# Relative attention: 16-bit score products in three passes, and two alternating banks for all side products

### Which function is being tuned?

```python
q = (h1 @ wq).reshape(b, l, H, DK)
k = (h1 @ wk).reshape(b, l, H, DK)
v = (h1 @ wv).reshape(b, l, H, DV)
qw = jnp.einsum('bihd,hdn->bihn', q, w_pos)
qr = jnp.einsum('bihn,ijn->bhij', qw, basis)
uk = jnp.einsum('hd,bjhd->bhj', u_param, k)[:, :, None, :]
vw = jnp.einsum('hd,hdn->hn', v_param, w_pos)
vr = jnp.einsum('hn,ijn->hij', vw, basis)[None]
bias = (qr + uk + vr) * scale
scores = jnp.einsum('bihd,bjhd->bhij', q, k) * scale + bias
attn = jax.nn.softmax(scores, axis=-1)
out = jnp.einsum('bhij,bjhd->bihd', attn, v)
out = out.reshape(b, l, H * DV) @ wo + bo
```

### What does the change do?

Queries and keys are kept as two float16 parts, a high one written by ScalarE and a low one, the remainder, written by VectorE after it. The score product becomes three float16 products summed in the same bank: high times high, high times low, low times high. The weights' scale of 16 is no longer divided out of queries and keys; the softmax scale and the basis carry it. `psO` is gone and `psA` has two banks. The 19 side products of an image, the two `weighted` among them, take the two banks in turn, and each waits for the reader of the product two places before it.

```diff
-SCALE = 1.0 / 8.0
+SCALE = 1.0 / (8.0 * W_REL * W_REL)
...
-        q = sb("rqT", [128, 2, 2, NQ], F32)
-        kT = sb("rkT", [128, 2, 2, N], F32)
+        q = sb("rqT", [128, 2, 2, 2, NQ], F16)
+        kT = sb("rkT", [128, 2, 2, 2, N], F16)
...
-        psO = ps("rpsO", [128, 512], F32)
-        psA = ps("rpsA", [128, 512], F32)
-        psX = psA[:, :].bitcast(F16)
+        psA = ps("rpsA", [128, 2, 512], F32)
...
+        Q1, K1, V, X, W0, O1, W1, Y, Q0, K0, O0 = 0, 2, 4, 6, 7, 9, 10, 12, 14, 16, 18
+        USES = 19
+        FREED = {Q1: ("q_out", 4, 3), Q1 + 1: ("q_out", 4, 4), K1: ("k_out", 4, 3), K1 + 1: ("k_out", 4, 4), V: ("v_out", 2, 1), V + 1: ("v_out", 2, 2),
+                 X: ("xs_out", 1, 2), W0: ("qw_out", 4, 5), W0 + 1: ("qw_out", 4, 6), O1: ("o_out", 2, 0), W1: ("qw_out", 4, 7), W1 + 1: ("qw_out", 4, 8),
+                 Y: ("y_read", 2, -1), Y + 1: ("y_read", 2, 0), Q0: ("q_out", 4, 5), Q0 + 1: ("q_out", 4, 6), K0: ("k_out", 4, 5), K0 + 1: ("k_out", 4, 6), O0: ("o_out", 2, 1)}
+        def side_bank(use, par):
+            return psA[:, (use + par) % 2, :]
+        def bank_free(pe, use, step):
+            use -= 2
+            for _ in range(2 * USES):
+                if use < 0:
+                    use, step = use + USES, step - 1
...
+                if used(use, step):
+                    name, per, more = FREED[use]
+                    pe.wait_ge(m[name], reached(step * per + more))
+                    return
+                use -= 2
+        PARTS = ((0, 0), (0, 1), (1, 0))
...
-            def queries(b, u, c):
-                project(psA[:, 0:N], QC0 + 128 * (2 * u + c)).then_inc(m["q_ready"], 1)
+            def queries(b, u, c, step, par):
+                use = (Q1 if u else Q0) + c
+                bank_free(pe, use, step)
+                project(side_bank(use, par)[:, 0:N], QC0 + 128 * (2 * u + c)).then_inc(m["q_ready"], 1)
...
-                    for hd in range(2):
-                        h = slice(64 * hd, 64 * hd + 64)
-                        last = nc.tensor.matmul(psS[:, hd, 0:N], q[h, u, c, QT * t:QT * t + QT], kT[h, u, c, :], start=True, stop=True, tile_position=(64 * hd, 0))
+                    for i, (qi, ki) in enumerate(PARTS):
+                        for hd in range(2):
+                            h = slice(64 * hd, 64 * hd + 64)
+                            last = nc.tensor.matmul(psS[:, hd, 0:N], q[h, u, c, qi, QT * t:QT * t + QT], kT[h, u, c, ki, :],
+                                                    start=(i == 0), stop=(i == 2), tile_position=(64 * hd, 0))
...
-            def queries_out(b, u, c):
+            def queries_high(b, u, c, par):
                 n = u * 2 + c
+                src = side_bank((Q1 if u else Q0) + c, par)
                 act.wait_ge(m["q_ready"], reached(b * 4 + n + 1))
-                nc.scalar.activation(q[:, u, c, 0:N], psA[:, 0:N], ACT.Identity, bias=W.ucol[:, n:n + 1], scale=1.0 / W_REL).then_inc(m["q_out"], 1)
+                nc.scalar.activation(q[:, u, c, 0, 0:N], src[:, 0:N], ACT.Identity, bias=W.ucol[:, n:n + 1]).then_inc(m["qh_ready"], 1)
+
+            def keys_high(b, u, c, par):
+                src = side_bank((K1 if u else K0) + c, par)
+                act.wait_ge(m["k_ready"], reached(b * 4 + (u * 2 + c + 1)))
+                nc.scalar.activation(kT[:, u, c, 0, :], src[:, 0:N], ACT.Copy).then_inc(m["kh_ready"], 1)
...
-            def keys_out(b, u, c):
-                dve.wait_ge(m["k_ready"], reached(b * 4 + (u * 2 + c + 1)))
-                nc.vector.tensor_scalar(kT[:, u, c, :], psA[:, 0:N], 1.0 / W_REL, None, ALU.mult).then_inc(m["k_out"], 1)
+            def keys_out(b, u, c, par):
+                src = side_bank((K1 if u else K0) + c, par)
+                dve.wait_ge(m["kh_ready"], reached(b * 4 + (u * 2 + c + 1)))
+                nc.vector.tensor_tensor(kT[:, u, c, 1, :], src[:, 0:N], kT[:, u, c, 0, :], ALU.subtract).then_inc(m["k_out"], 1)
+
+            def queries_low(b, u, c, par):
+                n = u * 2 + c
+                src = side_bank((Q1 if u else Q0) + c, par)
+                dve.wait_ge(m["qh_ready"], reached(b * 4 + n + 1))
+                nc.vector.scalar_tensor_tensor(q[:, u, c, 1, 0:N], src[:, 0:N], W.ucol[:, n:n + 1], q[:, u, c, 0, 0:N], ALU.add, ALU.subtract).then_inc(m["q_out"], 1)
...
-                elif j == 2 and half == 1 and prev:
-                    statistics(b - 1, b)
+                elif j == 2:
+                    if nxt:
+                        queries_low(b + 1, 0, half, par)
+                    if half == 1 and prev:
+                        statistics(b - 1, b)
```

More of the change, by code:

```diff
@@ L2414, in rel_attention, with used @@
         block = new_block()
+        Q1, K1, V, X, W0, O1, W1, Y, Q0, K0, O0 = 0, 2, 4, 6, 7, 9, 10, 12, 14, 16, 18
[3 more added lines that the diff above has]
+                 Y: ("y_read", 2, -1), Y + 1: ("y_read", 2, 0), Q0: ("q_out", 4, 5), Q0 + 1: ("q_out", 4, 6), K0: ("k_out", 4, 5), K0 + 1: ("k_out", 4, 6), O0: ("o_out", 2, 1)}
+        AHEAD = (X, W0, W0 + 1, W1, W1 + 1, Q0, Q0 + 1, K0, K0 + 1)
+        BEHIND = (O1, Y, Y + 1)
+        def side_bank(use, par):
+            return psA[:, (use + par) % 2, :]
+        def used(use, step):
+            if not isinstance(step, int) or 0 < step < B - 1:
+                return True
+            if step < 0 or step > B - 1:
+                return use in (AHEAD if step == -1 else BEHIND if step == B else ())
+            return use not in (BEHIND if step == 0 else AHEAD)
+        def bank_free(pe, use, step):
[3 more added lines that the diff above has]
+                    use, step = use + USES, step - 1
+                if isinstance(step, int) and step < -1:
+                    return
+                if used(use, step):
+                    name, per, more = FREED[use]
+                    pe.wait_ge(m[name], reached(step * per + more))
+                    return
+                use -= 2
         GROUPS = {0: (0, 1), 1: (2, 3), 2: (4,), 3: (5,), 4: (6,)}
         ON_ACT = (2, 5)
+        PARTS = ((0, 0), (0, 1), (1, 0))
         def tiles(j):
@@ L2534, in _, with project @@
         def _(pe):
-            def project(dst, col, high=NQ):
+            def project(dst, col):
                 for i in range(5):
@@ L2540, in project, with x_transposed @@
                 return last
-            def x_transposed(b):
+            def x_transposed(b, step, par):
+                bank_free(pe, X, step)
+                psX = side_bank(X, par).bitcast(F16)
                 pe.wait_ge(m["xc_ready"], reached(b + 1))
@@ L2547, in x_transposed, with position_queries, keys, values @@
                 last.then_inc(m["xT_ready"], 1)
-            def position_queries(b, u, c):
-                project(psA[:, 0:N], PC0 + 128 * (2 * u + c)).then_inc(m["qw_ready"], 1)
-            def queries(b, u, c):
-                project(psA[:, 0:N], QC0 + 128 * (2 * u + c)).then_inc(m["q_ready"], 1)
-            def keys(b, u, c):
-                project(psA[:, 0:N], KC0 + 128 * (2 * u + c)).then_inc(m["k_ready"], 1)
-            def values(b, ks):
+            def position_queries(b, u, c, step, par):
+                use = (W1 if u else W0) + c
+                bank_free(pe, use, step)
+                project(side_bank(use, par)[:, 0:N], PC0 + 128 * (2 * u + c)).then_inc(m["qw_ready"], 1)
+            def queries(b, u, c, step, par):
+                use = (Q1 if u else Q0) + c
+                bank_free(pe, use, step)
+                project(side_bank(use, par)[:, 0:N], QC0 + 128 * (2 * u + c)).then_inc(m["q_ready"], 1)
+            def keys(b, u, c, step, par):
+                use = (K1 if u else K0) + c
+                bank_free(pe, use, step)
+                project(side_bank(use, par)[:, 0:N], KC0 + 128 * (2 * u + c)).then_inc(m["k_ready"], 1)
+            def values(b, ks, step, par):
+                use = V if 0 in ks else V + 1
+                bank_free(pe, use, step)
                 for k in ks:
@@ L2562, in values, with output @@
                         K = 64 if i == 4 else 128
-                        last = nc.tensor.matmul(psA[0:NK, o:o + C], xs[0:K, STACK[i], NK * k:NK * k + NK], W.w[0:K, i, VC0:VC0 + C], start=(i == 0), stop=(i == 4))
+                        last = nc.tensor.matmul(side_bank(use, par)[0:NK, o:o + C], xs[0:K, STACK[i], NK * k:NK * k + NK], W.w[0:K, i, VC0:VC0 + C], start=(i == 0), stop=(i == 4))
                 last.then_inc(m["v_ready"], 1)
-            def output(ts):
+            def output(ts, step, par):
+                use = Y if 0 in ts else Y + 1
+                bank_free(pe, use, step)
                 for t in ts:
@@ L2569, in output @@
                     for k in range(2):
-                        last = nc.tensor.matmul(psA[0:TR, o:o + C], oT[:, k, TS * t:TS * t + TR], W.wo[:, k, :], start=(k == 0), stop=(k == 1))
```

(155 more changed lines are left out.)

30 lines of the change are left out of this document (14 added, 16 removed).

### What did one profiled run look like?

The page is one execution under the profiler, slowest core; times in us unless marked ns, Lnnn a source line. Parts: engine busy times, 40 slices in busy tenths (PEclk is TensorE's granted clock), DMA queues, the critical chain, the costliest instruction groups (busy, mean ns, idle before and its releaser), DMA issues. The chain is left out here.

```text
span 4895.5 us, 93858 instructions
## 1 busy us (share of the span) xinstructions
PE 3433.1 (70%) x26250; PEld 2320.3 (47%) x26251; DVE 3390.5 (69%) x9167; ACT 2512.6 (51%) x5568; POOL 1958.7 (40%) x2716
## 2 busy tenths in 40 slices
PE   8959455555555554486888389898899969830998
PEld 7835222223322322336888245555555538510787
DVE  4558899999999999746999456556555548531454
ACT  0001566666666666234555266666666646411554
POOL 0010667667666667300000043344334327237233
PEclk9965555555555555557999599999999989755999
DMA  4400000000000000300000155555555531222111
GB/s 89 84 13 0 7 9 9 9 9 9 10 10 9 9 9 11 107 4 13 0 0 0 49 174 169 177 169 176 173 170 176 164 112 45 74 66 82 42 50 37
DMA packets 357943, 309.24 MB, mean 63 GB/s; under 512 B 137206, under 2 KB 346795, under 8 KB 357858
## 3 DMA queue, kind: packets, MB, share of 16 engines
q1 hardware_dynamic: 346146, 294.42, 20.5%
q0 software_dynamic: 11712, 13.78, 0.9%
HBM read 146.79 MB, written 162.72 MB: 63 GB/s over the span
## 5 line engine op out<-in xcount | busy, mean ns | idle before, releaser
L681 POOL TENSOR_SCALAR e_bits<-e_bits,c 128x274 int32<-128x274 int32 x384 | 482.7, 1273 | 0.0
L690 POOL TENSOR_SCALAR probs<-e_bits,gfac 128x274 f16<-128x274 f32 x864 | 447.0, 517 | 63.9 <-issue 0.2
L747 PE MATMUL psS<-k,q 16*128 16x274 f16 x768 | 156.7, 404 | 448.1 <-DVE e_bits L944 448.1
L944 DVE SCALAR_TENSOR_TENSOR e_bits<-psS,bias,t 128x274 int32<-128x274 f32 x864 | 394.6, 494 | 0.1
L847 ACT ACTIVATE t<-psS,bias 128x274 int32<-128x274 f32 x864 | 380.3, 486 | 15.6
L844 ACT ACTIVATE bias<-mx,fbias 128x2 f32<-128x2 f32 (+1 forms) x480 | 142.1, 296 | 461.0 <-DVE mx L930 458.9
L930 DVE TENSOR_REDUCE mx<-psS 128x2 f32<-128x548 f32 (+1 forms) x480 | 320.4, 668 | 66.2 <-PE psS L747 64.4
L2931 DVE CUSTOM_DVE_ANT_0 rs<-rpsS,rbias 128x274 f32<-128x274 f32 x576 | 233.1, 438 | 184.2 <-issue 176.8
L2539 PE MATMUL rpsA<-rxs,rw 128*128 128x274 f16 (+1 forms) x1920 | 339.5, 289 | 29.4 <-DVE rxs L2906 14.4
L2492 POOL TENSOR_TENSOR rnm<-rmx,rminus 128x2 f32<-128x2 f32 (+1 forms) x320 | 62.1, 194 | 730.9 <-DVE rmx L2931 632.4
L2497 POOL TENSOR_TENSOR rs<-rs,rrden 128x548 f32<-128x548 f32 (+1 forms) x320 | 322.5, 1008 | 11.7 <-DVE rrden L2936 8.3
(11 more groups left out here) (444 smaller groups left out, 8950.7 us busy)
## 6 DMA issues: line engine op xcount, KB each, us to landing
rel_scratch<-rpos SPq DMA_DIRECT2D x256, 401.0 KB, 3.2
rbias<-rel_scratch SPq DMA_DIRECT2D x256, 274.0 KB, 3.3
patches<-in_x SPq DMA_DIRECT2D x448, 42.0 KB
ctx_scratch<-ctxs SPq DMA_DIRECT2D x96, 137.0 KB, 2.1
cin<-ctx_scratch SPq DMA_DIRECT2D x32, 411.0 KB, 3.2
rel_scratch<-rpos SPq DMA_DIRECT2D x64, 200.5 KB, 2.7
sorted_scratch<-l1zero SPq DMA_DIRECT2D x90, 98.0 KB, 1.8
f2xs<-sorted_scratch SPq DMA_DIRECT2D x45, 196.0 KB, 2.5
```

The costliest lines, as they stand in the source:

```text
L681: last = nc.gpsimd.tensor_scalar(e[:, p, t, :], e[:, p, t, :], S.c1[:, :], 2.0 ** 23, ALU.mult, ALU.max)
L690: last = nc.gpsimd.tensor_scalar(pr[:, p, t, 0:N], ef[:, p, t, :], g[:, p, t:t + 1], PROB_BIAS, ALU.mult, ALU.add)
L944: last = nc.vector.scalar_tensor_tensor(e[:, p, 2 * j + i, :], psS[:, slot, i, 0:N], b2[:, slot, i:i + 1], t16[:, slot, i, :], ALU.add, AL ...
```

### What were the times without the change?

| | |
|---|---|
| time, median of 3 runs | 4902.64 us |
| time of the profiled execution | 4897.22 us |
| span of the profiled execution | 4895.5 us |
| TensorE busy over the span | 3433.1 us (70%) |
| VectorE busy over the span | 3390.5 us (69%) |
| ScalarE busy over the span | 2512.6 us (51%) |
| GpSimd busy over the span | 1958.7 us (40%) |
| first and last start of a score product | 2808.2 and 3991.7 us |

### Did it help?

The edit saved 1.3% of the run time.

The changed kernel takes 4839.07 us (median of 4 runs, 4833.79 to 4841.79), and the kernel before, run beside it, 4901.18 us. The ratio is 0.9873 with a 95% interval of 0.9856 to 0.9891: 62 us, or 1.3%, are gone. The profiled execution took 4840.49 us. Outside the stage of the change the traces are nearly the same: up to 2780 us TensorE is busy 1719.13 us before and 1720.42 after, and from the last image's first output copy to the end it is 886.2 us before and 887.3 after.

What follows compares the result with a forecast made beforehand. The prediction took TensorE to set the pace, with short hand-over gaps left. From 4902.6 us it took 60 for the score product and 35 for bank waits, and added 5 for delay: about 4812 us, range 4750 to 4870.

Steps and rivals of the forecast that it cites:

- TensorE sets the pace in the stage: Steady stage where the change acts: TensorE busy 964.55 of 1070 us, ScalarE 700.38, VectorE 633.45; only short hand-over gaps left.
- Score product: Ten score groups per image, 32 images: three float16 pairs about 0.55 us against 0.74 in float32, about 60 us less.
- Side bank: Waits for the one side bank, about 88 us over 32 images: a second bank gives under half, 35 us.
- The limit that the prediction named: Other waits close in: ScalarE's position copy between parts, and the product with the values behind the last transposed copy.
- Longer hand-over: VectorE waits for ScalarE's high part before copying transposes and before the statistics; some delay reaches the next scores: 5 us added.
- The strongest way to the slower side: In-order ScalarE-to-VectorE hand-over lengthens query and key turns; 128 us added, 60 back: about 4970 us; slower by over 0.2%: 0.08.

### Why was the prediction right in direction and range, and what it mis-sized?

**The outcome.** The forecast was 4812 us, in a range of 4750 to 4870, with faster at 0.88; measured were 4839.07 us. The direction and the range held; the gain was 62 us where 90 had been forecast, and the sum was wrong in its largest term, the 60 us for the score product.

**The main cause of the gain is the ring of two banks.** The ring alone, with float32 scores, took 42.5 us off (4856.58 against 4899.09). The score passes with their split of queries and keys (high part by ScalarE, then low part by VectorE), but with one bank, made the kernel 28 us slower (4927.41). With the ring under them the same passes and split are worth 20 us more than the ring alone (62 less 42.5). So the ring removes the old waits, and it also pays for the longer hand-over that the split brings: laid under passes and split it is worth 90 us (28 and 62). The ring is two edits, the second bank and the product with the values moved into the ring; they were not tried apart.

**The three terms as measured.** Ring 42.5 us, score passes on the ring 30 us (72.5 less 42.5, with queries and keys written in one instruction each), and 10 us lost to the split: together 62 us. Forecast were 35, 60 and 5.

**TensorE sets the pace in the stage: held, with a condition.** It was busy 90.1% of the steady stage (2860 to 3930 us) before and 90.5% (2860 to 3875 us) after. But shortening its work alone did not shorten the stage as much: with one bank and one-step copies the passes gave 14 us where the arithmetic of the starts had said 60. TensorE's idle time rose by about 0.7 us per image there, as a projection then waits for the reader of the bank, and that reader's time had not changed.

**Score product, forecast 60 us: mis-sized.** The prediction took the duration of three float16 pairs to be 0.55 us against 0.74 in float32, and 0.19 us off each of ten groups of scores per image. Measured were durations of 0.53 us in the clear and 0.63 behind a projection, and what counts is the distance to the next product. From the ring alone to the ring with passes an image at full clock became 1.16 us shorter (35.72 to 34.56), 37 us over 32 images, and the time 30 us. The distance from a score group to the next product falls by 0.20 us (0.66 to 0.46) at three of eight groups. It falls by 0.12 (0.68 to 0.56) at groups that stand right behind a projection, of which there are five, and in the short fifth part of a slot (a slot is half the heads of an image), two groups per image, by 0.13 (0.49 to 0.36). That makes 1.46 us per image. Some 0.3 us of it do not arrive; one of the five groups stands before the transposes of x, which wait for GpSimd in any case. What sets the groups behind a projection apart is seen in the timeline: scores behind a projection start 0.58 us after the projection's start, while transposes behind one start 0.80 us after it. The last product of a projection uses only 64 rows, and the scores of the other half start beside it. By the Trainium skill, "TensorE: Matmul & The Clock Gate", section "Part 3: Packing small matmuls — row/col tiling", products on different row groups of the array run at the same time, and the trace agrees: two products of 401 columns take 0.34 us together, and one of them alone 0.341 us on average. The float32 scores start as early, yet only the float16 groups are longer there (0.56 against 0.46, float32 0.68 against 0.66); why was not tried.

**Side bank, forecast 35 us: near, with a reading that does not carry it.** The ring alone gave 42.5 us. The prediction took under half of 79.5 us of waits, as the three largest. They are not the three largest: the wait of the weight load for the copy of x, 19.2 us, is above the smallest of them, 18.6. And two of the three are idle times of the weight load, which runs beside the products, so the sum is not idle time of TensorE. That under half came through is in part luck. The limit that the prediction named did hold: the product with the values still waits for the last transposed copy, 49.4 us in 1000 us with the ring alone, and a second bank does not touch that.

**Longer hand-over, forecast 5 us: right in kind, a little small.** With the ring it costs 10 us (72.5 less 62). The intervals of the two times, some 8 us to either side, do not make that sure, but an image at full clock says the same, 34.88 us against 34.56. The prediction let VectorE's delay reach the next scores; it does not, as TensorE has no wait for queries or keys left. It reaches the transposes of the next image. That image's input x is also kept as a high and a low part, both made by GpSimd, and the transposes wait for the low one, 22.1 us in the stage against 10.1 without the split. VectorE makes the low queries before it normalises the next image, and so the low part starts 9.64 us after the slot's first scores (3229.15 to 3238.79) where it starts 9.21 us after them without the split (3230.05 to 3239.26). With GpSimd's low part moved one part earlier the stage runs at 34.56 us per image, the same as without any split.

**The strongest way to the slower side, forecast 4970 us: real, but only with one bank.** The hand-over from ScalarE to VectorE before the bank is free cost 42 us there (4927.41 against 4885.00), as TensorE waited up to 0.8 us for the low queries. The ring is what kept this off the full change.

**A term that the prediction did not have: the clock.** The granted clock in the steady stage was 0.99 before and 0.98 after. Before, three images were 3.1 to 3.2 us longer than their neighbours, 9.5 us in all; after, six were 1.6 us longer and three 3.2 us, 19.1 us in all. The profile has as many stretches at the lower clock, three and nine. So some 10 us more than before go to stretches at the lower clock. With the ring and the passes, but no split, it is 26.8 us, at a granted clock of 0.97, against 9.4 us with the ring alone; that difference is more than the 7 us that lie between 37 us at full clock and 30 us of time.

### What carries over to other kernels?

A single PSUM bank that many small products share should be costed as a turn: the product, the copy or copies that read it, and the wait of the next product. Here a copy split over two engines in series lengthened the turn (42 us), and shorter scores did little for it (14 us). A second bank, taken in turn, let them be worth more (10 us lost and 30 us gained), so such parts should be judged together and each tried alone. Price a shorter product by the distance between the starts of neighbours in the timeline, at each kind of neighbour, and not by its duration; and look at single images at the same granted clock, as here up to 26.8 us of the stage hung on the clock.

### What did the runs show of the hardware?

The granted clock falls from 2.4 GHz to 1.2 GHz for short stretches in six of the seven kernels, all busy on TensorE for 88 to 92% of the stage. In the full change one such stretch, and beside it an image without one, read:

```profile
3262.00:3268.50 6.50, 6.05 (x39) 2.84 (x40) 1.30 (x8) 1.47 (x4) 1.77 (x3) 0.54 0.57 171
3215.00:3250.00 35.00, 31.61 (x299) 18.73 (x300) 23.44 (x92) 25.62 (x67) 14.94 (x24) 1.00 0.60 184
```

In the timeline of that stretch the product with the values takes 3.10 us, where it otherwise takes 1.66; it comes right after an idle time of 1.30 us:

```profile
3262.45 3.10 PE L2697 MATMUL rpsA<-rpT,rv 92*32 92x288 f32 x24 [1.30 <-DVE rpT L2956]
```

In an image that keeps the full clock the same idle time stands ahead of this product, so it alone does not decide:

```profile
3227.56 1.66 PE L2697 MATMUL rpsA<-rpT,rv 92*32 92x288 f32 x24 [1.30 <-DVE rpT L2956]
```

The image with this stretch takes 3.1 us longer (38.02 against 34.88). The kernel with passes, split and one bank, where TensorE idles most (899.76 of 1070 us busy), is the one at a clock of 1.00, and the one with ring and passes is at 0.97. The Trainium skill, "TensorE: Matmul & The Clock Gate", section "A second HAM failure mode: psum-queue depth-cycling", tells of a kernel in which short idle times between groups of products make the clock go back and forth. Here the short idle times do not order the kernels: the one with the most idle time has no such stretch in 2860 to 3930 us. What sets the stretches off was not tried.
